# Cross-attention softmax on one core: row maxima subtracted in a VectorE pass, one wide exponential, sums by a VectorE reduction

**Trace summary.** The page is one execution under the profiler, slowest core; times in us unless marked ns, Lnnn a source line. Parts: engine busy times, 40 slices in busy tenths (PEclk is TensorE's granted clock), DMA queues, the critical chain, the costliest instruction groups (busy, mean ns, idle before and its releaser), DMA issues.

```text
span 3821.6 us, 89401 instructions
## 1 busy us (share of the span) xinstructions
PE 3655.3 (96%) x26618; PEld 3327.7 (87%) x26618; DVE 2967.5 (78%) x7250; ACT 2397.0 (63%) x8054; POOL 2159.1 (56%) x2686
## 2 busy tenths in 40 slices
PE   8999999989999999999999999999999999998898
PEld 7898889988988989988898889989889888998876
DVE  7888878866888868875888868876788886886566
ACT  6666667735666657753666657763666666774454
POOL 6655656656566546655656646656565654665211
PEclk9999989999999979999999989999999997999899
DMA  2000000000000000000000000000100000000100
GB/s 89 11 5 11 12 12 16 11 6 28 12 11 5 11 12 17 16 7 11 29 6 11 11 7 17 16 12 1 34 11 5 11 12 12 16 11 12 62 11 11
DMA packets 20730, 59.81 MB, mean 16 GB/s; under 512 B 3120, under 2 KB 7216, under 8 KB 20528
## 3 DMA queue, kind: packets, MB, share of 16 engines
q1 hardware_dynamic: 18656, 55.75, 4.4%
q10 hardware_dynamic: 1872, 1.62, 0.2%
HBM read 55.26 MB, written 2.10 MB: 15 GB/s over the span
## 4 chain that ended last, share of the span: by engine, by line
PE 78%; DVE 7%; issue 7%; POOL 3%; ACT 3%; DMA 0%; POOLq 0%; DVEq 0%; ACTq 0%; SPq 0%
PE sc L230 9%; PE pj L230 6%; PE pj L232 5%; PE pj L231 5%; PE sc L231 5%; PE sc L232 5%; PE pt L443 5%; PE pv L467 5%; PE po L230 4%; PE po L232 4%; PE po L231 4%; PE pt L720 3%; PE pv L468 3%; PE pv L230 2%; PE pv L231 2%
## 5 line engine op out<-in xcount | busy, mean ns | idle before, releaser
L623 POOL TENSOR_TENSOR prob<-prob,rsum 128x512 f32<-128x512 f32 x512 | 532.5, 1040 | 686.4 <-DVE rsum L545 686.1
L521 ACT ACTIVATE prob<-sc,nbias 128x256 f32<-128x256 f32 x1024 | 476.0, 470 | 192.6 <-DVE nbias L562 186.9
L510 ACT ACTIVATE part<-pv 64x256 f32<-64x256 f32 x512 | 193.5, 378 | 389.5 <-PE pv L468 387.5
L867 POOL TENSOR_TENSOR prob<-prob,rsum 128x308 f32<-128x308 f32 x256 | 179.0, 699 | 449.8 <-DVE rsum L815 449.8
L614 POOL TENSOR_TENSOR otl<-otr,oth 128x256 fp32r<-128x256 f32 x512 | 376.9, 736 | 40.2
L559 DVE TENSOR_REDUCE nmax<-sc 128x2 f32<-128x512 f32 x512 | 352.3, 688 | 53.5 <-PE sc L232 50.8
L566 DVE TENSOR_TENSOR ptl<-pt,pth 128x512 fp32r<-128x512 f32 x512 | 348.9, 681 | 12.0 <-ACT pth L503 11.8
L230 PE MATMUL sc<-qkh 64*128 64x256 f32 x1024 | 339.4, 331 | 15.1 <-issue 14.9
L467 PE MATMUL pv<-pth,vhl 128*128 128x256 f32 x1024 | 320.7, 335 | 19.6 <-DVE otr L575 17.2
L798 ACT ACTIVATE prob<-sc,nbias 128x77 f32<-128x77 f32 x1024 | 318.3, 324 | 27.0 <-DVE nbias L829 21.0
L611 POOL TENSOR_TENSOR oth<-otr,ones 128x256 fp32r<-128x256 f32 x512 | 314.9, 615 | 35.7 <-DVE otr L575 25.9
(11 more groups left out here) (237 smaller groups left out, 13865.3 us busy)
## 6 DMA issues: line engine op xcount, KB each, us to landing
staged<-in_wts SPq DMA_DIRECT2D x83, 512.0 KB, 3.3
landed<-in_wts SPq DMA_DIRECT2D x11, 512.0 KB, 7.0
out_y<-otr SPq DMA_DIRECT2D x8, 256.0 KB, 2.1
xres<-in_x SPq DMA_DIRECT2D x1, 1792.0 KB, 12.8
brow<-in_rows ACTq DMA_DIRECT2D x4, 384.0 KB, 4.4
prob<-in_wts SPq DMA_DIRECT2D x2, 512.0 KB, 3.5
prob<-in_ctx_t SPq DMA_DIRECT2D x1, 312.0 KB, 5.9
brow<-in_ctx_t SPq DMA_DIRECT2D x1, 312.0 KB, 6.9
```

The lines of the kernel that those rows point to most:

```text
L521: last = act.activation(prob[:, m, q * S:(q + 1) * S], sc[m][:, q * S:(q + 1) * S], ACT.Exp, bias=nbias[:, m, q:q + 1], scale=SCALE, accum ...
L623: pool.tensor_tensor(v, v, rsum[:, (h - 1) % 2, 0:2].unsqueeze(2).to_broadcast([P, 2, S]), ALU.mult).then_inc(a_nm, 1)
```

**Timings so far.**

- time, median of 3 runs: 3803.0 us (3798.6 to 3821.66)
- profiled execution, its own time: 3821.66 us
- its span: 3821.6 us
- TensorE matmul busy: 3655.3 us (96%)
- VectorE busy: 2967.5 us (78%)
- ScalarE busy: 2397.0 us (63%)
- GpSimd busy: 2159.1 us (56%)

**Reference program.**

```python
DEPTH = 4; DIM = 256; HEADS = 16; DIM_HEAD = 64; CTX = 192
SCALE = DIM_HEAD ** (-0.5)
# x (8, 256, 256), context (8, 77, 192), float32

def _mha(q, k, v):
    attn = jax.nn.softmax(jnp.einsum('bhqd,bhkd->bhqk', q, k) * SCALE, axis=-1)
    out = jnp.einsum('bhqk,bhkd->bhqd', attn, v)
    b, h, n, d = out.shape
    return out.transpose(0, 2, 1, 3).reshape(b, n, h * d)

for i in range(DEPTH):
    ...
    x = sa + x
    h = _ln(x, ln2_g[i], ln2_b[i])
    q = h @ w_q[i]
    kv = context @ w_kv[i]
    k, v = jnp.split(kv, 2, axis=-1)
    ca = _mha(_heads(q), _heads(k), _heads(v)) @ w_ca_o[i] + b_ca_o[i]
    x = ca + x
    ...
```

**Modification.** VectorE adds the negated maxima to the four groups of scores in one pass, from PSUM into the SBUF tile of the probabilities, in place of the small product that made the bias. ScalarE then applies the exponential in place over all 4 x 77 elements in one instruction, scale included, with no bias and no accumulation. VectorE reduces the exponentials to four sums ahead of the reciprocal. TensorE's next scores into the same PSUM bank wait for the subtraction instead of for the exponential; the wait for the transposes of pair p-2, which read the same buffer of the probabilities, moves from ScalarE to VectorE.

```diff
--- before.py
+++ after.py
@@ -165,7 +165,8 @@
         a_xr = sem("a_xr")
         b_sc = sem("b_sc")
         b_mx = sem("b_mx")
-        b_nb = sem("b_nb")
+        b_sh = sem("b_sh")
+        b_sm = sem("b_sm")
         b_ex = sem("b_ex")
         b_rc = sem("b_rc")
         b_nm = sem("b_nm")
@@ -727,7 +728,7 @@
                 m = p % 2
                 pe.wait_ge(pj_free, a.uses + p + GIVEN)
                 if old(2):
-                    pe.wait_ge(b_ex, N(2))
+                    pe.wait_ge(b_sh, N(2))
                 for q in range(2):
                     qs = slice(q * P, (q + 1) * P)
                     last = mm3(pe, sc[m][:, q * 2 * KP:(q + 1) * 2 * KP], (qkh[:, m, qs], qkl[:, m, qs]),
@@ -790,16 +791,8 @@
                 last.then_inc(b_pc, 1)
             if new:
                 m = p % 2
-                act.wait_ge(b_nb, N(0))
-                if old(2):
-                    act.wait_ge(b_tp, N(2))
-                for k in range(4):
-                    q, j = k // 2, k % 2
-                    last = act.activation(prob[:, m, k * KC:(k + 1) * KC],
-                                          sc[m][:, q * 2 * KP + j * KP:q * 2 * KP + j * KP + KC], ACT.Exp,
-                                          bias=nbias[:, m, k:k + 1], scale=SCALE,
-                                          accum_out=psums[:, m, k:k + 1])
-                last.then_inc(b_ex, 1)
+                act.wait_ge(b_sh, N(0))
+                act.activation(prob[:, m, 0:4 * KC], prob[:, m, 0:4 * KC], ACT.Exp, scale=SCALE).then_inc(b_ex, 1)
             if new and p % 2 == 0:
                 if old(3):
                     act.wait_ge(b_pv, N(3))
@@ -812,6 +805,9 @@
             if old(1) and (new or p - 1 < 0):
                 n = (p - 1) % 2
                 dve.wait_ge(b_ex, N(1))
+                dve.tensor_reduce(psums[:, n, :], prob[:, n, 0:4 * KC].rearrange("p (g k) -> p g k", g=4), AX.X,
+                                  ALU.add).then_inc(b_sm, 1)
+                dve.wait_ge(b_sm, N(1))
                 dve.reciprocal(rsum[:, n, :], psums[:, n, :]).then_inc(b_rc, 1)
             if new and p % 2 == 1:
                 b_v_dve(dve, p // 2, a.vuses + B_V_OF[p // 2])
@@ -826,7 +822,11 @@
                 dve.tensor_reduce(nmax[:, m, :], sc[m][:, 0:4 * KP].rearrange("p (g k) -> p g k", g=4)[:, :, 0:KC],
                                   AX.X, ALU.max, negate=True).then_inc(b_mx, 1)
                 dve.wait_ge(b_mx, N(0))
-                dve.tensor_scalar(nbias[:, m, :], nmax[:, m, :], SCALE, None, ALU.mult).then_inc(b_nb, 1)
+                if old(2):
+                    dve.wait_ge(b_tp, N(2))
+                dve.tensor_tensor(prob[:, m, 0:4 * KC].rearrange("p (g k) -> p g k", g=4),
+                                  sc[m][:, 0:4 * KP].rearrange("p (g k) -> p g k", g=4)[:, :, 0:KC],
+                                  nmax[:, m, :].unsqueeze(2).to_broadcast([P, 4, KC]), ALU.add).then_inc(b_sh, 1)
                 if not (p == 7 and mode == "last"):
                     b_qk_dve(dve, (p + 1) % NPAIR, a.uses + p + 1)
                 if p == 6:
```

**Effect.** Slower: a run takes 1.8% more time than it did.

The changed kernel takes 3878.54 us (median of 4 runs, 3876.17 to 3881.68), the kernel before 3801.85 us in the same job (3798.6 to 3821.66): ratio 1.0175, 95% interval 1.0141 to 1.021. It is slower, by 67 us by the ratio (54 to 80 us); the two medians lie 77 us apart.

What follows compares the result with a forecast made beforehand. The prediction took TensorE as the limit before, VectorE after: 0.59 us added per pair less 0.28 us of waits, 0.31 us x 256 = 79 us, put at 68 for overlap; 3803 + 68 = 3871 us, range 3832 to 3905.

Steps and rivals of the forecast that it cites:

- The forecast's own sum: Cross-attention stage: 0.31 us per pair more over 256 pairs, 79 us in all.
- overlap of short instructions: Cross-attention stage: pipelined overlap may save some of the 79 us, so 68 us was put.
- the added work would outrun VectorE's waits: Cross-attention, VectorE: 0.59 us added per pair against 0.28 us of waits, making VectorE the limit.
- ScalarE's relief: Cross-attention, ScalarE: four 324 ns exponentials become one of 0.51 us, work that doesn't set the pace.
- the rival by which the sooner exponential would keep TensorE the limit: Cross-attention: sums fall into VectorE's gaps, probabilities split sooner; about 3805 us, within 1% given chance 0.15.
- The price of the passes: VectorE, 308 elements per pair: subtraction 0.47 us, sums 0.476 us or perhaps 0.42 us from SBUF.
- The sum of VectorE's work: VectorE per pair: two passes added, 0.36 us scaling gone, net about 0.53 us; 0.59 us with the hop.
- the further hop before the reciprocal: VectorE: one more semaphore hop ahead of the reciprocal, some 0.06 us per pair.
- the forecast pace of 4.77 us: Cross-attention: VectorE becomes the limit at about 4.77 us per pair, against 4.46 us before.
- TensorE is busy all of it: Cross-attention before the change: TensorE busy throughout at 4.46 us per pair, with VectorE close behind.
- The order of VectorE's work: Cross-attention loop: TensorE's next projection waits for VectorE's maximum, shift and low parts; no size given.

Runs made afterwards that it cites:

- run 3776: The changed kernel with the low parts of the projections ahead of the subtraction and no pass for the sums: 3776.19 us, beside 3822.33 us of the kernel before.

**Why the prediction was right, and where its steps were off.**

The forecast was 3871 us (3832 to 3905), slower by over 1%; measured were 3878.54 us, and 1.75% by the ratio.

Part of the agreement is luck. The forecast's own sum gave 79 us, and 11 us were taken off for overlap of short instructions without a row behind them; the pace measured at full clock makes 58 us, and the rest of the 67 is not in the pace at all.

**The main cause.** That the added work would outrun VectorE's waits and make it the limit was right. In the cross-attention stage VectorE had 0.31 us per pair of waiting in the kernel before (10.0 us for scores, 3.1 us for the exponential and 1.0 us for ScalarE's part of the transposed probabilities in 200 us, 44.9 pairs), and the change gave it 0.52 us more work (busy 3.92 to 4.44 us per pair). The waits were used up (1.3 us in 200 left), VectorE became the limit, and TensorE's projections came to wait for its low parts (their first weight loads sat idle 14.0 us in 200, against 4.4). The pace went from 4.455 to 4.683 us per pair: 0.228 us x 256 = 58 us of the 67. With only the sums moved to VectorE, the pace lost 0.16 us per pair and the kernel took 1.0068 of before (1.004 to 1.0096). With the subtraction and no sums it lost 0.065 us (1.0082, 1.0048 to 1.0116), although VectorE then still waited 14.0 us in 200 for scores: that part comes from the subtraction (479 ns) standing between the maxima and the low parts, where the scaling (360 ns) stood. The two add up to the whole by the pace. The ratios don't divide like the paces, because they also hold the time at half clock, which differs from run to run: two runs with only the sums moved, at a mean granted clock of 0.964 and 0.965, took 40 and 46 us more than the median of the kernel before's seven runs at that clock (3818 us), where 0.16 x 256 is 41; and at 0.960 to 0.963 the runs with only the subtraction took 15 to 19 us more than runs of the kernel before at the same clock, where 0.065 x 256 is 17.

The pace in us per pair for the four ways of having the new passes in the changed kernel (each way's profiled run, first layer):

| | subtraction ahead of the low parts | subtraction behind them |
|---|---|---|
| with the pass for the sums | 4.683 (the changed kernel) | 4.52 |
| without it | 4.52 | 4.34 |

**ScalarE's relief is worth nothing: right.** With one wide exponential in the kernel before and nothing else, ScalarE's busy time fell from 157 to 125 us in 200 and the time stayed (0.9998, 0.9972 to 1.0024). That answers the rival by which the sooner exponential would keep TensorE the limit: VectorE waited 5 us longer for scores instead.

**The price of the passes: right within its bounds.** Forecast were 0.47 us for the subtraction and 0.42 to 0.476 us for the sums; measured 479 and 467 ns. The sum of the forecast used the 0.42, which was 0.05 too low. The Trainium skill ("VectorE: DVE Perf Modes", section "The TRN2 errata — SBUF-src ops pay a fixed extra latency per instruction") gives (N + 151) / 0.96 ns for an fp32 tensor_tensor add, measured there at 512 and 2048 elements; for 308 elements that makes an estimate of 478 ns. The row's 479 ns, with the scores read from PSUM, agrees. The wide exponential took 461 ns from SBUF where 0.51 us were estimated from rows that read PSUM; where it read PSUM, in the run with ScalarE alone relieved, it took 518 ns. The sum from SBUF was no cheaper than the maxima from PSUM (467 against 466 ns).

**The sum of VectorE's work: the net was 0.52 us instead of 0.53, the hops stayed as they were.** The net came out by two errors that offset each other: by durations the exchange is 0.59 us (0.479 + 0.467 - 0.360), and about 0.07 us of it lies over neighbouring instructions and adds no busy time. The forecast put 0.06 us on top for the further hop before the reciprocal, a size that the rows it named don't show (1.9 us in 56 ahead of the scaling, 0.03 us each). The idle time besides waits was 0.22 us per pair before and 0.22 after. So the forecast pace of 4.77 us was 0.09 us too slow, most of it by that hop.

**"TensorE is busy all of it": wrong as a floor.** It was taken to be the limit in the kernel before. With the sums left out and the subtraction behind the low parts, eight pairs took 34.7 to 34.8 us against 35.6 before, and the one run 3776 us beside 3822 us. TensorE's record was full (199.69 of 200 us) because matmuls overlap: 1530 of them, most of 270 to 330 ns, lie in those 200 us. The Trainium skill ("Perfetto Trace Analysis", section "Identifying the Most-Contended Engine") warns of this and points to the busy share of the weight loads instead: 184.64 of 200 us before, 188.37 in the faster kernel, so the trace agrees. TensorE did lose 0.11 us per pair to the loop through VectorE (scores, maxima, bias, low parts of the projections, next projection): its weight loads ahead of the projections sat idle 4.4 us in 200 before and 0.2 in that kernel.

**The order of VectorE's work was counted as free: wrong.** The forecast named the loop but gave it no term. With the low parts of the projections put ahead of the subtraction, the changed kernel's own instructions took 1.0023 of before (0.9999 to 1.0047), 4.52 us per pair. Of the 0.16 us that came back, 0.11 lie in VectorE's own sequence: an instruction that waits for the one just before it starts 0.50 us after it, an independent one 0.40 us (maxima, then subtraction or low part). Of the other 0.05 us, 0.02 are VectorE's smaller waits (1.3 to 0.4 us in 200); the rest wasn't isolated. With no pass for the sums, and so with waits left on VectorE, the same change of order was worth 0.17 to 0.18 us, which is the shorter way to TensorE. The loss therefore hangs on where the subtraction was put as much as on the sums.

**What added work costs once VectorE is full.** With the sums taken twice, the pace lost a further 0.34 us per pair (one run), for a pass that occupies 0.39 us from start to start: nearly paid in full.

**The remaining 9 us.** They aren't in the pace at full clock. Each cross-attention stage begins at half clock, and how long that lasts differs from stage to stage and from run to run. Rows of the kernel before, first layer, then of its second layer, then of the changed kernel's first: length, PE busy, granted clock, and last the DMA share and GB/s.

```profile
500.00:510.00 10.00, 9.42 (x53) 0.71 0.00 0
510.00:520.00 10.00, 10.00 (x81) 1.00 0.17 55
...
1400.00:1410.00 10.00, 10.00 (x45) 0.50 0.15 53
1410.00:1420.00 10.00, 10.00 (x78) 0.98 0.01 2
```

```profile
510.00:520.00 10.00, 9.98 (x44) 0.50 0.07 22
520.00:530.00 10.00, 10.00 (x54) 0.61 0.09 33
530.00:540.00 10.00, 9.70 (x72) 1.00 0.00 1
```

From the first to the last maxima, the stage of the kernel before took 282.3 us where the clock came back early and 289.5 to 289.8 where it came back late. All four stages of the changed kernel took long (301.9 to 305.3 us). Against the long ones of before that is 12 to 16 us per layer, about what 64 pairs at 0.228 us make (14.6).

The whole times say the same. Of 26 runs of the kernel before in a later job, the seven with a mean granted clock of 0.969 to 0.973 took 3795 to 3804 us, and the 13 with 0.963 to 0.965 took 3815 to 3826 us, median 3821. The four runs of the changed kernel had 0.963 to 0.965 and took 3876 to 3882 us, median 3879: 57 us above those, which is the 58 us of the pace. Three of the four runs of the kernel before behind the ratio took 3799 to 3803 us, as the runs at the higher clock did. So the rest of the 67 us, and of the 77 between the medians, fits a kernel before that had the short beginnings more often in those runs; nothing shows that the change lengthens them, and four runs can't rule it out.

**What to carry to other kernels.**

An engine that is 88% busy in a stage has less room than its idle time says: subtract the short hops that stay (0.22 us per pair here), and only its waits (0.31 us) can absorb new work; nearly all beyond them is paid. Even the waits don't absorb all of a step that stands in the loop through the critical engine: the subtraction without the sums, in place of the shorter scaling, cost 0.065 us per pair with 14.0 us of waits in 200 left. Moving work from an engine that doesn't set the pace (ScalarE, 79% busy in the stage) to one next to the limit costs time even where it saves more busy time than it adds (199 us saved, 134 added). And a step that the critical engine doesn't wait for belongs behind what it does wait for, with independent work between dependent neighbours: the order alone was worth 0.16 us of 4.68 per pair.

**What the runs showed of the hardware.**

- On VectorE, an instruction that waits by semaphore for the one just before it starts 0.50 us after the start of a 128x308 reduction of 0.47 us, an independent one 0.39 to 0.40 us. The Trainium skill ("VectorE: DVE Perf Modes", section "The DRAIN you can't avoid") says that eight copies in a row took the same time with a semaphore after each as with one at the end, so that the semaphore cost nothing extra there. Behind a reduction in this kernel the two kinds of neighbour differ by 0.10 us, and for this case the measurement decides.
- The granted TensorE clock fell to 0.50 (1.2 GHz) at the start of each cross-attention stage; around the barrier ahead of the first one TensorE had been busy for 6.3 to 7.4 us of ten. It came back to 1.00 (2.4 GHz) at different times in stages of the same code: after 27 us of half clock in one stage of the kernel before and 44 to 48 us in the other three, with 282.3 and 289.5 to 289.8 us for the stage.
- The mean granted clock of a run sorts the times of one kernel: 26 runs of the kernel before spread from 3795 us at 0.973 to 3830 us at 0.960.
